# Expert blocks listed by segments, final sums of twelve sequences moved beside the last blocks, and router steps spread over eight blocks

**Trace summary.** The page is one execution under the profiler, slowest core; times in us unless marked ns, Lnnn a source line. Parts: engine busy times, 40 slices in busy tenths (PEclk is TensorE's granted clock), DMA queues, the critical chain, the costliest instruction groups (busy, mean ns, idle before and its releaser), DMA issues.

```text
span 3221.3 us, 74414 instructions
## 1 busy us (share of the span) xinstructions
PE 2454.2 (76%) x24646; PEld 1576.1 (49%) x24646; DVE 2180.4 (68%) x6265; ACT 1620.0 (50%) x3370; POOL 1503.0 (47%) x1644
## 2 busy tenths in 40 slices
PE   2378859888889667723779669999999999958881
PEld 1266636666667456522668523333333333327771
DVE  3476756666656455456877668888888888836665
ACT  1245624444445355412447537676666667636660
POOL 5752054554443446556330264566566561135551
PEclk9988979998889799955889869999999999979995
DMA  7133222222212133222322211111111111012225
GB/s 162 55 94 104 86 81 64 68 67 58 64 57 67 34 102 106 76 85 79 96 85 81 60 57 43 44 40 54 40 39 55 39 41 42 12 44 72 70 73 167
DMA packets 250056, 222.86 MB, mean 69 GB/s; under 512 B 67079, under 2 KB 230669, under 8 KB 249165
## 3 DMA queue, kind: packets, MB, share of 16 engines
q1 hardware_dynamic: 216028, 148.82, 16.8%
q0 software_dynamic: 33664, 69.27, 7.1%
HBM read 114.00 MB, written 107.53 MB: 69 GB/s over the span
## 4 chain that ended last, share of the span: by engine, by line
PE 49%; DVE 15%; issue 13%; ACT 8%; another core or an unknown queue 6%; DMA 4%; SPq 3%; POOL 2%; ACTq 1%; DVEq 0%; POOLq 0%
PE PS L567 9%; PE PS L764 7%; PE PS L571 6%; PE PS L733 5%; PE PS L712 5%; PE PS L660 4%; DVE mxs L1654 3%; ACT arena L913 3%; ACT arena L970 2%; DVE xr L1346 2%; PE PS L716 2%; PE PS L720 2%; PE PS L782 2%; PE PS L741 2%
## 5 line engine op out<-in xcount | busy, mean ns | idle before, releaser
L1031 ACT ACTIVATE arena<-PS 128x512 f32<-128x512 f32 (+1 forms) x1344 | 701.9, 587 | 351.2 <-PE PS L733 175.5
L1174 POOL DMA_INDIRECT slot_inputs<-xs,slots x512 | 509.1, 994 | 539.7 <-PE PS L733 214.4
L1654 DVE TENSOR_REDUCE mxs<-PS 128x1 f16<-128x512 f32 x1024 | 650.4, 685 | 115.3 <-PE PS L712 105.3
L1248 POOL DMA_INDIRECT G<-block_outputs,places x256 | 253.0, 988 | 582.6 <-DMA block_outputs<-arena 293.8
L913 ACT ACTIVATE arena<-PS 128x256 f16<-128x256 f32 (+2 forms) x586 | 255.3, 442 | 366.2 <-remote 154.6
L712 PE MATMUL PS<-w,q 96*128 96x512 f16 x1024 | 398.0, 390 | 41.0 <-DVE mxs L1654 31.1
L1183 POOL DMA_INDIRECT choice_outputs<-arena x284 | 299.3, 1054 | 246.3 <-DVE arena L1567 83.3
L733 PE MATMUL PS<-q,w 100*128 100x512 f16 x1024 | 391.3, 385 | 18.7 <-ACT arena L1031 15.3
L1658 DVE TENSOR_REDUCE mxs<-PS 128x2 f16<-128x320 f32 x512 | 241.2, 491 | 223.1 <-PE PS L720 211.7
L571 PE MATMUL PS<-ident,arena 128*128 128x128 f32 x1084 | 213.4, 300 | 146.7 <-DMA arena<-slot_inputs 64.1
L1567 DVE TENSOR_TENSOR arena<-PS,arena 128x256 f16<-128x256 f32 x284 | 119.5, 421 | 283.5 <-ACT arena L913 256.9
(11 more groups left out here) (216 smaller groups left out, 4377.8 us busy)
## 6 DMA issues: line engine op xcount, KB each, us to landing
arena<-slot_inputs SPq DMA_DIRECT2D x284, 129.0 KB
block_outputs<-arena SPq DMA_DIRECT2D x142, 128.0 KB
qk_parts<-qk SPq DMA_DIRECT2D x64, 256.0 KB
G<-choice_outputs SPq DMA_DIRECT2D x64, 256.0 KB
q<-qk_parts SPq DMA_DIRECT2D x128, 96.0 KB
slot_inputs<-xs,slots POOLq DMA_INDIRECT x512
qk_parts<-qk SPq DMA_DIRECT2D x64, 128.0 KB
W<-qk_parts SPq DMA_DIRECT2D x128, 48.0 KB
```

The lines of the kernel that those rows point to most:

```text
L1031: activate(pT[:, u % PTR, 0:n], PS[:, SC0 + u % NSC[a], 0:n], ACT.Exp, scale=SCALE).then_inc(s_pe, 1)
L1174: g.indirect_dma_start(Xs, bass.IndirectOffsetOnAxis(ap=slots[:, s, c, k:k + 1], axis=0), xs[:, n % XSR, c if f % 2 else 0, k], None).then ...
L1654: vec.tensor_reduce(mxs[:, m % 2, p % NT, QROWS + col:QROWS + col + 1], PS[:, MX0 + u % NMX], AX, ALU.max)\
```

**Starting point.**

| what | value |
|---|---|
| median of three runs | 3224.03 us |
| profiled execution | 3223.05 us |
| its span | 3221.3 us |
| busy over the span: PE, DVE, ACT, POOL | 76%, 68%, 50%, 47% |
| granted TensorE clock, mean | 0.898 |
| 195 to 255 us (routers beside blocks, ffn(0)): PE, DVE, POOL busy | 43.5, 36.7, 34.3 of 60 us, clock 0.82 |
| 2900 to 3140 us (blocks of ffn(3)): PE, DVE busy | 208.3, 146.2 of 240 us, clock 1.00 |
| 3140 to 3221 us (last blocks and final sums): PE, DVE busy, DMA share | 11.0, 45.8 of 81 us, 59% |

**Reference program.**

```python
x = x + 0.5 * L0_ffn(layernorm(x))                 # ffn(0), hidden width 256
x = x + L0_attn(layernorm(x))                      # window of 32, 16 heads
x = x + 0.5 * L0_ffn(layernorm(x))                 # ffn(1)
x = x + 0.5 * L1_ffn(x)                            # ffn(2), hidden width 512
x = x + L1_attn(x)                                 # full attention
x = x + 0.5 * L1_ffn(x)                            # ffn(3), the last layer

def ffn(x):                                        # E = 8 experts, K = 2
    scores = router(x)
    top_vals, top_idx = top_k(scores, 2)
    return sum over the 2 choices of weight * expert[top_idx](x)
```

**Patch.** Each layer's table lists its blocks by segments: `CUTS` gives the sequences at which a segment ends, and blocks that hold rows of an earlier segment come earlier. The tables' arithmetic is done for all segments at once (`PARTS` = 3 at most). In ffn(3), with cuts after 8 and 12 sequences, the final sums of sequences 0 to 11 are taken in the block loop, one every two blocks from block 49 on; their fetches and the stores of earlier sums are issued by SyncE between the loads of blocks. The router of a sequence beside blocks takes nine steps (0 to 8) in place of seven, its positions come from five products in place of fourteen and use another bank, and DVE's `parted` of the block comes ahead of the router's steps. Of GpSimd's work beside the blocks, the `rstd` of a sequence comes after the whole scatter of the sequence three before.

```diff
+CUTS = [[4], [], [4], [8, 12]]
+PARTS = 3
...
         def beside(f, b):
             if f % 2:
                 return []
-            return [(s, b - 1 - APART * (s - JOIN)) for s in range(JOIN, SEQS) if 0 <= b - 1 - APART * (s - JOIN) <= 6]
-
-        def last_in(k, ring):
-            return (NBLK - 1 - k) // ring * ring + k
+            return [(s, b - 1 - APART * (s - JOIN)) for s in range(JOIN, SEQS) if 0 <= b - 1 - APART * (s - JOIN) <= 8]
+
+        def last_in(k, ring, most=NBLK):
+            return (most - 1 - k) // ring * ring + k
+
+        def whole(s):
+            return NBLK if s >= CUTS[3][-1] else 4 * min(c for c in CUTS[3] if c > s) + E - 1
+
+        BEHIND = CUTS[3][-1]
+
+        def summed(b):
+            s = (b - whole(0) - XRING - 2) // 2
+            return s if 0 <= s < BEHIND and (b - whole(0)) % 2 == 0 else None
...
# SyncE, in the loop over blocks, ahead of the load of block b
                 for b in range(NBLK + STLAG):
+                    if f == 3 and b < NBLK and summed(b + 1) is not None:
+                        out_and_fetch(summed(b + 1))
...
+            def out_and_fetch(s):
+                if s >= 2:
+                    sp.wait_ge(s_cmb, nth(3, s - 2))
+                    sp.dma_start(ov[s - 2], xr[:, s - 2]).then_inc(s_out, 16)
+                if valid(s):
+                    fetch(3, s)
...
             ffn(3)
-            fetch(3, 0)
-            fetch(3, 1)
-            for s in range(SEQS):
-                sp.wait_ge(s_cmb, nth(3, s))
-                sp.dma_start(ov[s], xr[:, s]).then_inc(s_out, 16)
-                if valid(s + 2):
-                    fetch(3, s + 2)
+            for s in range(BEHIND, SEQS + 2):
+                out_and_fetch(s)
...
# TensorE, positions of a sequence's rows
-                for k in range(NT + 1):
-                    o = PS[:, b, k * E:(k + 1) * E]
-                    for i in range(k):
-                        ins = mm(o, ones16[:], oh16[:, i], start=i == 0, stop=i == NT - 1 or (k == NT and i == NT - 1))
-                    if k < NT:
-                        ins = mm(o, below[:], oh16[:, k], start=k == 0, stop=True)
+                mm(PS[:, b, 0:(NT + 1) * E], below[:], flat(oh16[:]), start=True, stop=False)
+                for d in range(1, NT + 1):
+                    ins = mm(PS[:, b, d * E:(NT + 1) * E], ones16[:], flat(oh16[:, 0:NT + 1 - d]), start=False, stop=d == NT)
...
                 def beside_block(b):
                     for s, k in beside(f, b):
-                        if k == 2:
+                        if k == 3:
                             if s > JOIN:
-                                pe.wait_ge(s_rpr, nth(f, s - 1))
+                                pe.wait_ge(s_rlr, nth(f, s - 1))
                             router_in(f, s, RB)
-                        if k == 3:
+                        if k == 4:
                             router_logits(f, s, RB)
-                        if k == 4:
-                            pe.wait_ge(s_rlr, nth(f, s))
-                            router_positions(f, s, RB)
+                        if k == 6:
+                            pe.wait_ge(s_yev, blk(f, b - LAG - 1))
+                            router_positions(f, s, places_bank(s))
...
# GpSimd
             def beside_ffn(f):
-                router_rstd(f, JOIN)
-                router_rstd(f, JOIN + 1)
+                for s in range(JOIN, JOIN + 3):
+                    router_rstd(f, s)
                 for s in range(JOIN, SEQS):
                     scatter(f, s, 0, range(NT))
-                    if valid(s + 2):
-                        router_rstd(f, s + 2)
                     scatter(f, s, 1, range(NT))
+                    if valid(s + 3):
+                        router_rstd(f, s + 3)
...
# DVE, the list of n blocks over m = 8 * segments (other_blocks, once a layer)
+            def list_blocks(f, first, n, m):
+                chunk = 1024 // m
+                for at in range(0, n, chunk):
+                    ...
+                    link(vec.tensor_tensor(ge, bcast(bidx[:, c], m), bcast(tend[0:1, 0:m], w, 1), ALU.is_ge))
+                    link(vec.tensor_tensor(tg, ge, bcast(tdel[0:1, 0:m], w, 1), ALU.mult))
+                    link(vec.tensor_reduce(toff[:, c], tg, AX, ALU.add))
+                    steps = estep[:].rearrange("p j e -> p (j e)")[:, 0:m - 1]
+                    link(vec.tensor_tensor(ge[:, :, 0:m - 1], ge[:, :, 0:m - 1], bcast(steps, w, 1), ALU.mult))
+                    link(vec.tensor_reduce(teid[:, c], ge[:, :, 0:m - 1], AX, ALU.add))
...
# DVE, beside the blocks
                         if k == 0:
                             ...
                             router_stats(f, s)
-                        if k == 2:
+                        if k == 1:
                             router_norm(f, s)
-                        if k == 4:
+                        if k == 5:
                             router_top(f, s, RB)
                             router_places(f, s)
                             router_diff(f, s)
-                        if k == 5:
-                            router_slots(f, s, RB)
-                        if k == 6:
+                        if k == 7:
+                            router_slots(f, s, places_bank(s))
+                        if k == 8:
                             router_weights(f, s)
                             if s == LASTS:
                                 other_blocks(f)
...
                 for b in range(NBLK + LAG + 1):
                     if b + 1 < NBLK:
                         turned(b + 1)
+                    if 1 <= b <= NBLK:
+                        parted(b - 1)
                     beside_block(b)
...
-                    if 1 <= b <= NBLK:
-                        parted(b - 1)
                     if f < 2 and b < NBLK:
                         gated(b)
                     if f >= 2 and b < NBLK:
                         expert(b)
                     if f >= 2 and b >= LAG + 1:
                         stored(b - LAG - 1)
+                    if f == 3 and summed(b) is not None:
+                        combine(3, summed(b))
...
             ffn(3)
-            for s in range(SEQS):
+            for s in range(BEHIND, SEQS):
                 combine(3, s)
```

More of the change, by code:

```diff
@@ L119, in build @@
         ids = sb("ids", [P, 2, SEQS, NT], I32)
-        upto = sb("upto", [P, E, E])
-        kstep = sb("kstep", [P, E, 33])
+        upto = sb("upto", [P, PARTS * E, PARTS * E])
+        kstep = sb("kstep", [P, 33])
         bidx = sb("bidx", [1, NBLK])
@@ L142, in build @@
         oh2 = sb("oh2", [P, 2, NT, E])
-        oh16 = sb("oh16", [P, NT, E], F16)
+        oh16 = sb("oh16", [P, NT + 1, E], F16)
         posr = sb("posr", [P, 2, NT + 1, E])
@@ L154, in build @@
         places = sb("places", [P, SEQS, 2, NT], I32)
+        tcut = sb("tcut", [P, PARTS, E])
         tcnt = sb("tcnt", [P, E])
         tnb = sb("tnb", [P, E])
-        tdone = sb("tdone", [P, E + 1])
+        thigh = sb("thigh", [P, PARTS + 1, E])
+        tlen = sb("tlen", [P, PARTS * E])
+        tbase = sb("tbase", [P, PARTS * E + 1])
         tstart = sb("tstart", [P, E])
[L159 to L164, removed]
+        tfrom = sb("tfrom", [P, E, PARTS])
+        tshift = sb("tshift", [P, PARTS * E + 1])
+        tjump = sb("tjump", [P, PARTS * E])
+        estep = sb("estep", [1, PARTS, E])
+        ttri = sb("ttri", [P, PARTS * E, PARTS * E])
+        tend = sb("tend", [P, PARTS * E])
         teid = sb("teid", [1, NBLK])
         toff = sb("toff", [1, NBLK])
-        tdel = sb("tdel", [P, E])
+        tdel = sb("tdel", [P, PARTS * E])
         tabi = sb("tabi", [1, 4, NBLK], I32)
@@ L203, in build, with tcmp, tge @@
         spare = q3[:].rearrange("p r g t -> p (r g t)").bitcast(F32)
[L204 to L207, removed]
+        past = spare[:, 0:8 * NT * PARTS * E].rearrange("p (n e) -> p n e", e=PARTS * E)
+        def tcmp(n):
+            return spare[:, 0:32 * n].rearrange("p (e k) -> p e k", e=n)
+        def tge(i, n, m):
+            return spare[0:1, 1024 * i:1024 * i + n * m].rearrange("p (b e) -> p b e", e=m)
         PS = ctx.enter_context(nc.psum_tensor("PS", [P, 8, T], F32))
@@ L344, in xbanks, with places_bank @@
             return 1 + f % 2
+        def places_bank(s):
+            return YB + (1 + APART * (s - JOIN) + 6 + 1) % 2
         def beside(f, b):
@@ L474, in fetch @@
             def fetch(f, s):
-                if s == 0:
+                if s == 0 or (f == 3 and whole(s) > whole(s - 1)):
                     for k in range(XRING):
-                        sp.wait_ge(s_ysc[k], block_done(f, last_in(k, XRING)))
+                        sp.wait_ge(s_ysc[k], block_done(f, last_in(k, XRING, whole(s) if f == 3 else NBLK)))
                 if s >= 2:
@@ L688, in ffn @@
                         pe.wait_ge(s_rpr, nth(f, JOIN - 1))
+                    for s, k in beside(f, b):
+                        if k == 7:
```

(94 more changed lines are left out.)

**Outcome.** The kernel after takes 3290.73 us (median of 8 runs, 3287.01 to 3297.88), the kernel before in the same session 3225.76 us (8 runs, 3223.24 to 3233.88). The ratio is 1.02, 95% interval 1.0187 to 1.0213: 65 us slower. The profiled execution spans 3288.5 us against 3221.3 us.

A forecast was written before the change was run, and what follows sets the result against it. The prediction named no single bound for the whole kernel, pricing waits of TensorE, DVE work and GpSimd's scatters. Its terms, -41 +38 +6 -13 -8 -4 +7 = -15 us, gave 3209 us, range 3178 to 3238.

The forecast's parts named there:

- Final sums moved into the block loop: Final sums, ffn(3): twelve leave the tail, -41 us; TensorE waits some 4 us in each of ten rounds, +38 us.
- Longer list of blocks in the last layer: Block list ahead of ffn(3): five passes over 1704 elements, not four over 568; about +8 us on DVE, +6 on path.
- Router steps spread over eight blocks: Routers beside blocks: steps further apart remove about 2.2 of 14.3 us per three blocks; -13 us ffn(0), about -8 ffn(2).
- Fewer position products and longer lists: Fewer position products save some 4 us; longer lists and larger row translations in ffn(0) and ffn(2) cost 7 us.
- The slower case: ffn(3) rounds lose 6 us each, scatters queue behind fetches, clock falls, GpSimd holds routers: 3245 us; slower given 0.24.

**Why the prediction was wrong.**

The forecast was 3209 us, 15 us faster than the kernel before, with a range of 3178 to 3238 us; the kernel after came out at 3290.73 us against 3225.76 us, 65 us slower. One step failed, and by more than the whole forecast; of the others the sums held and the longer list was priced too high.

- **Final sums moved into the block loop: right in mechanism and in size.** It was said that twelve sums leave the tail (-41 us) and that each of ten rounds then makes the load of a coming block wait (+38 us together). Measured: the tail is 42.3 us shorter, TensorE waits ten times for a load, 38.2 us together, and the blocks of these rounds take 39.5 us longer. SyncE takes its work in order: it issued no block load until the sum two before was done. The whole stage is 2.0 us longer.
- **Longer list of blocks in the last layer: +6 us forecast.** The first block was turned 3.0 us later, and by block 10 nothing of it was left. This term was mis-sized; how the next blocks caught up was not looked into.
- **Router steps spread over eight blocks: the step that failed.** It was said that steps further apart take 2.2 of 14.3 us off three blocks with a router, -13 us in ffn(0) and -8 us in ffn(2), since TensorE waits almost 2 us for DVE's norm and again for the one-hot rows. (The second wait was 0.71 to 1.67 us in the kernel before, not almost 2.) The waits for the norm did go. But ffn(0) became 28.3 us longer and ffn(2) 45.7 us longer. With the old schedule put back, and all else of the change kept, the kernel took 3200.36 us against 3207.12 us of the kernel before on that chip (ratio 0.9985, interval 0.9963 to 1.0007). So the new schedule of the routers is the main cause of the loss, and two things in it made most of it.
- **First: GpSimd's eight indirect DMAs came into one unbroken run**, because the rstd of a later sequence, which had stood between the fourth and the fifth with a wait, was put behind the eighth. From about the fifth on TensorE and ScalarE stood or crawled: in one round of ffn(0) TensorE was busy for all of the 5.13 us of the first four and for 0.66 of the 4.75 us of the last four. The kernel before with only this rstd moved took 14 us more, and its three blocks in ffn(0) went from between 14.3 and 14.6 us to between 17.8 and 18.6 us, as long as in the kernel after. With the store of the next point moved as well, issuing the eight in three groups brought three blocks in ffn(0) from 18.1 to between 15.3 and 16.2 us, ffn(0) down by 14.3 us and ffn(2) by 5.0 us. The prediction counted GpSimd's eight DMAs only as a rate that keeps the gain from being larger; what their grouping does to the other engines was not in the rows that it used, though the last routers before, which had eight in a row, did show TensorE standing 1.2 us between single matmuls.
- **Second: the position products were put into a bank that block outputs use**, so TensorE waited for the store of the block three before. In ffn(2) DVE makes that store behind a sum and the statistics of a sequence, and the wait was 3.2 to 4.9 us in four of the rounds. With the store moved ahead of both, ffn(2) became 25.4 us shorter and the ratio to the kernel before fell from 1.02 to 1.0107. This wait stands in the diff; the prediction priced what the new steps take away and not what their new wait is for.
- **Fewer position products and longer lists** (-4 and +7 us forecast). With the old schedule in the changed kernel ffn(0) was 10.2 us longer than in the kernel before and ffn(2) 2.5 us shorter, while the whole was no slower; the first attention, which the changes do not touch, varied by 24 us among the profiled runs, more than either term, so their sizes stay open.

The slower case that the prediction named (3245 us) was of the wrong kind: it had rounds of the moved sums that lose 6 us each, partly by a falling clock, and routers at their old pace. The clock did fall in these rounds (0.80 in place of 1.00), but they lost 4 us each, and the routers became slower than before.

What stays open: with both repairs, the store ahead of the router's steps and the indirect DMAs in groups, the kernel is still 0.36% slower than before. In ffn(2) TensorE then still waits 2.8 us a round ahead of the position products for the store, and 2.6 to 2.8 us behind them until DVE has read the positions out of the shared bank; the same bank without the wait wasn't tried, because two engines would use it at once. How the single costs add in ffn(2) is not settled either: the run of eight made that layer no longer in the kernel before, while issuing it in groups gained 5.0 us in the kernel after.

**What to carry to other kernels.**

Work that is spread out takes new buffers and new places in each engine's program with it: look up what each new wait is for, and where the engine that must release it does so, before counting the waits that go. A small instruction between two halves of a long run can be what lets other engines through (here 1.94 us between the fourth and the fifth indirect DMA); read what it separates before moving it. An in-order queue that carries both prefetches and stores is a chain: a load behind "wait for the result, store it" is no prefetch any more.

**What the hardware showed that was not expected.**

A run of GpSimd's indirect DMAs (128 rows each, 1.27 us from one to the next) left the other engines alone for four, and from about the fifth on held up TensorE and ScalarE. In three of the rounds of ffn(0) in the kernel after, TensorE, DVE and ScalarE all stood for 4.06 to 4.82 us; in the kernel before with eight in a run, matmuls that else come every 0.12 us came one by one, up to 1.42 us apart. DVE was not held in itself: in ffn(2) of that kernel, during the last four of a run, DVE was busy for 5.28 of 5.95 us, TensorE for 2.40 us and ScalarE not at all. That layer became no longer, which suggests, but does not show, that the run costs time only where TensorE or ScalarE is what the layer waits for. The cause isn't known. One candidate is the supply of instructions: the Trainium skill, Runtime: NRT & Kernel Launch, section "Instruction fetch mechanics", says that engines refill their instructions by a DMA queue in blocks of 16 KiB, mostly hidden. The trace has such packets (one of 0.02 MB between 226 and 228 us, none from 228 to 236 us), and no run here tells whether a refill was late.
